# Two layers of attention and experts on one chip: the first transfers put in another order, dummy matmuls on a bf16 tile, and new orders for every engine

## The chip, the cores and the metric

The kernel runs on the 8 cores of one Trainium2 chip; each core works on two of the 16 batches and nothing is exchanged between cores. The metric is the device time in microseconds of the slowest core, and a kernel's time is the median over its runs. Engines are named PE (TensorE; PEld are its weight loads), ACT (ScalarE), DVE (VectorE), POOL (GpSimd) and SP (SyncE, which issues most DMAs).

## The reference

```python
def reference(x, w_q, w_k, w_v, w_o, Wq, Wk, Wv, Wpost, Wr, Wg, Wu, Wd, Sg, Su, Sd):
    x = x + attn_a(layernorm(x), w_q, w_k, w_v, w_o)     # causal, 16 heads of 64
    x = x + ffn(layernorm(x), Wr, Wg, Wu, Wd, Sg, Su, Sd)
    x = x + attn_b(layernorm(x), Wq, Wk, Wv, Wpost)      # not causal, gelu ahead of Wpost, adds its input
    x = x + ffn(layernorm(x), Wr, Wg, Wu, Wd, Sg, Su, Sd)
    return x                                             # x is (16, 256, 128), float32

def ffn(x, ...):
    shared = silu(x @ Sg) * (x @ Su) @ Sd
    probs = softmax(x @ Wr)                              # 16 experts, the best 2 kept
    return shared + sum(cw[e] * (silu(x @ Wg[e]) * (x @ Wu[e]) @ Wd[e]) for e in range(16))
```

## The kernel before, in words

A core holds two batches of 256 tokens of 128 numbers each. They go through eight stages: attention of the first layer for batch 0 and 1 (stages 0 and 1), experts (2 and 3), attention of the second layer (4 and 5), experts (6 and 7). Stages of the two batches are interleaved, so that one batch's matmuls cover the other's softmax or router.

A stage begins on DVE with `stats` (BN_STATS, BN_AGGR), `eps`, then POOL's `pow` (the inverse root), DVE's `norm` (xn, L845), and PE's `x_t` (L635), two transposes of xn into a bank; ACT's `x_hi` and DVE's `x_lo` split the transposed tokens into a high and a low part. Products that need precision take three passes, high by high, high by low and low by high (`three`, L613 to L615), at fp32r. Attention works in pairs of heads: `qk` (queries and keys of a pair), ACT's copy `qk_hi`, `scores` (L682), DVE's `max`, ACT's `exp`, DVE's `rec`, POOL's `scale`, PE's `turn` (transposes of the probabilities, L694), DVE's `take_turn` (the copy into probs_t, L888), `av` (L708), ACT's `heads`, and `out` (L721), which adds up in one bank for the whole stage until DVE's `add` (L896) puts it on x. An expert stage has `logits`, eight `router` and three `cw_split` steps on DVE with one `router_exp` on ACT between, `cw_t` (the transposes of the routing weights, L752), ACT's `take_cw`, then for each of nine blocks `gate_up`, ACT's `silu`, DVE's `hidden`, `spread` (L773), DVE's `weigh` and `down`. The number behind a step's name is its stage, head, pair or block.

The first four `qk` of all are done in one plain f32 product (`qk` for n < PLAIN, L659) from the raw weights and the unsplit tokens xt_full, so that they don't wait for the splitting of the weights.

The order of every engine's steps is written out by hand in the table ORDER, and with each PE step the PSUM banks (0 to 7) that it fills; a step first waits for what last used its bank (`wait_bank`). All semaphore counts follow from these orders. `fill:n` in PE's order is n transposes of the identity into bank 7 (`fill`, L606 to L610), whose result nobody reads; the table has 31 of them ahead of x_t:0 and 6 between the second and third plain qk.

The first layer's weights come in six pieces of 128x512 f32 (0 to 3 queries and keys in turn, 4 and 5 values), each with a semaphore of its own: SP issues the first tokens, pieces 4, 5, 3 and the second tokens (L410 to L413), ACT pieces 0, 1, 2 (L502 to L503). ACT's `a_hi` and DVE's `a_lo` split a piece. Later weights are loaded by SP behind waits on PE's progress.

Of the kernel before, what the change touches and what calls it, by code (L numbers as in the profile page):

```python
# [7 lines left out]
BF16 = mybir.dt.bfloat16  # L8
# [35 lines left out]
        v:2=6 qk:4=1 qk:5=4 v:3=5 qk:7=2 v:0=6 x_t:1=7 turn:0=0 qk:6=4 turn:3=3 turn:2=0 scores:5=7,1 scores:4=5,4
        turn:1=0 v:6=1 qk:9=6 turn:5=5 qk:8=4 qk:10=0 turn:4=3 turn:7=7 turn:6=2 av:0=1 scores:6=4,7 scores:7=2,3
        scores:8=5,1 scores:9=7,6 turn:8=3 turn:11=2 qk:12=0 turn:10=3 av:2=4 av:1=6 av:3=7 turn:13=4 turn:9=5
        qk:11=2 out:0=6 out:3 out:1 turn:12=5 v:5=7 turn:15=3 out:2 turn:14=0 scores:11=4,1 scores:12=5,2
        scores:10=0,7 av:5=4 av:6=3 av:7=1 av:4=7 turn:18=3 out:5 turn:16=4 turn:17=0 out:6 out:7 turn:19=7 out:4
        turn:22=1 qk:15=5 qk:13=2 v:7=6 turn:23=7 qk:14=5 v:4=3 x_t:2=1 turn:20=6 scores:15=2,0 scores:13=7,4
        scores:14=1,5 turn:21=3 logits:0=0 gate_up:1=6 gate_up:2=2 av:9=5 av:11=7 av:10=4 av:8=0 turn:25=1  # L50
        gate_up:4=3 gate_up:3=5 turn:24=6 gate_up:5=1 gate_up:0=7 gate_up:6=0 gate_up:7=4 turn:27=6 turn:30=7
        out:10=5 out:8 turn:26=2 turn:28=1 out:11 out:9 turn:29=7 turn:31=2 cw_t:0=6 av:12=3 av:15=2 av:13=6 av:14=7
        out:12 spread:5=4 spread:3=3 spread:4=1 out:13 out:15 out:14 spread:8=0 gate_up:8=6 spread:2=7 spread:6=2
        spread:7=3 down:0=1 down:4 down:5 spread:1=4 down:3 down:2 down:1 x_t:3=5 down:6 down:7 down:8 gate_up:9=7
        logits:1=2 gate_up:11=4 gate_up:10=3 gate_up:14=6 gate_up:13=0 gate_up:15=5 x_t:4=1 gate_up:12=2 gate_up:17=7
        cw_t:1=3 gate_up:16=4 spread:10=0 qk:17=1 spread:11=3 spread:15=5 spread:13=2 qk:16=0 spread:12=6 qk:18=5
        v:8=3 scores:17=2,1 scores:16=7,0 scores:18=3,5 qk:20=4 spread:17=1 qk:19=6 down:10=0 down:11 spread:16=1
        down:15 down:13 spread:14=7 down:17 scores:19=6,4 scores:20=2,7 turn:32=1 qk:21=5 down:14 down:9 down:16
        down:12 turn:34=3 turn:35=6 turn:33=2 qk:23=1 v:11=0 qk:22=4 turn:37=5 x_t:5=7 v:10=6 scores:21=0,3
        scores:22=4,2 turn:36=6 v:9=5 qk:25=7 qk:26=3 turn:38=0 qk:24=5 v:15=1 turn:39=4 scores:23=0,6 scores:24=5,2  # L60
        av:17=7 av:18=3 av:16=7 turn:43=4 turn:41=0 qk:27=7 turn:45=3 v:12=1 turn:40=0 turn:44=3 scores:26=6,7
        scores:25=0,2 scores:27=4,5 av:20=1 av:19=3 turn:42=7 turn:47=6 qk:29=1 qk:28=2 turn:46=7 qk:30=0 v:14=6
        v:13=5 turn:50=7 av:23=4 av:21=3 av:22=2 scores:28=1,0 scores:29=5,4 turn:54=3 turn:51=2 turn:48=6 out:21=7
        qk:31=3 out:16 out:19 turn:49=6 turn:55=1 out:23 out:18 out:17 out:22 turn:53=4 out:20 turn:52=6
        scores:31=3,5 scores:30=2,0 av:25=1 av:26=4 av:24=7 av:27=6 x_t:6=2 turn:57=0 turn:59=4 turn:58=3 turn:60=6
        logits:2=2 gate_up:19=5 gate_up:23=4 turn:61=0 gate_up:18=2 turn:63=6 turn:62=3 turn:56=0 gate_up:20=7
        av:30=1 av:29=6 av:31=0 av:28=3 cw_t:2=5 gate_up:21=2 out:24=0 out:30 out:25 out:31 out:27 spread:21=1
        spread:19=3 spread:20=5 spread:23=6 out:28 out:26 spread:22=7 out:29 gate_up:24=2 gate_up:22=5 gate_up:26=1
        gate_up:25=3 down:21=4 spread:26=0 x_t:7=5 down:18 spread:25=2 spread:24=6 down:19 logits:3=5 gate_up:27=6
        gate_up:28=1 gate_up:30=7 down:20 gate_up:29=3 down:24 down:22 gate_up:32=5 gate_up:31=2 cw_t:3=0 down:25  # L70
        gate_up:33=1 down:26 spread:29=6 spread:31=3 down:23 spread:30=7 spread:28=0 spread:33=2 down:27=1
        gate_up:35=7 down:30 spread:35=0 gate_up:34=4 spread:32=6 spread:34=5 down:31 down:33 down:29 down:32 down:28
# [2 lines left out]
        x_full:0 a_hi:0 x_hi:0 a_hi:1 a_hi:4 qk_hi:1 a_hi:2 qk_hi:0 a_hi:5 qk_hi:2 a_hi:3 qk_hi:3 exp:0 exp:1 exp:3
        take_v:1 take_v:2 exp:7 exp:2 qk_hi:5 exp:5 x_hi:1 qk_hi:4 take_v:3 qk_hi:6 exp:6 take_v:0 exp:4 exp:11 exp:8
        qk_hi:7 take_v:6 qk_hi:8 exp:10 exp:9 heads:0 qk_hi:9 e_hi:1 e_hi:4 qk_hi:10 exp:13 exp:15 exp:14 heads:2
        exp:12 heads:1 exp:18 heads:3 qk_hi:12 b_hi:2.0 exp:19 exp:17 qk_hi:11 b_hi:1.0 take_v:5 e_hi:2 exp:16
        b_hi:1.1 e_hi:3 exp:22 heads:6 heads:5 heads:4 exp:23 heads:7 b_hi:0.1 e_hi:0 exp:25 exp:20 qk_hi:15 exp:21
        take_v:7 qk_hi:13 b_hi:2.1 x_hi:2 qk_hi:14 take_v:4 b_hi:0.0 exp:24 exp:30 exp:31 exp:26 silu:1 exp:28 exp:27  # L80
        heads:9 router_exp:0 exp:29 heads:11 heads:8 heads:10 silu:3 silu:0 silu:2 silu:5 silu:7 silu:4 take_cw:0
        heads:12 silu:6 heads:13 heads:14 heads:15 silu:8 x_hi:3 silu:9 router_exp:1 silu:10 silu:11 silu:13 silu:12
        x_hi:4 silu:15 take_cw:1 silu:14 silu:16 qk_hi:17 silu:17 qk_hi:16 qk_hi:18 take_v:8 exp:35 exp:33 qk_hi:20
        qk_hi:19 exp:32 exp:34 exp:37 exp:36 exp:38 exp:40 exp:39 qk_hi:21 exp:41 qk_hi:23 take_v:11 qk_hi:22 x_hi:5
        take_v:10 exp:43 exp:42 take_v:9 exp:44 qk_hi:25 qk_hi:24 exp:45 qk_hi:26 heads:17 exp:46 heads:16 heads:18
        take_v:15 qk_hi:27 exp:47 exp:49 exp:48 take_v:12 exp:53 exp:52 heads:20 exp:51 exp:50 exp:55 qk_hi:29 exp:54
        qk_hi:28 heads:19 qk_hi:30 gelu:2.1 take_v:13 heads:23 heads:21 heads:22 take_v:14 gelu:2.0 gelu:2.3 gelu:2.2
        exp:56 qk_hi:31 exp:59 exp:58 exp:57 exp:60 exp:61 heads:26 exp:62 x_hi:6 heads:27 exp:63 router_exp:2
        silu:19 gelu:3.1 heads:24 heads:25 silu:18 heads:31 gelu:3.0 heads:30 gelu:3.3 heads:28 take_cw:2 silu:21
        silu:20 heads:29 gelu:3.2 silu:23 silu:22 silu:24 silu:25 x_hi:7 silu:26 silu:27 router_exp:3 silu:28 silu:30  # L90
        silu:29 silu:32 take_cw:3 silu:31 silu:33 silu:35 silu:34""",
    "dve": """
# [952 lines left out]
```

## Time and profile before

| what | us |
|---|---|
| time, median of 3 runs | 195.27 (193.86 to 195.28) |
| profiled execution: span of the slowest core (its time is listed by the span alone) | 192.2 |
| spans of the 8 cores in it | 190.8 to 192.2 |
| PE busy | 186.2 |
| DVE busy | 151.4 |
| ACT busy | 132.3 |
| POOL busy | 81.1 |

The span reaches from the first to the last instruction of the program on a core; the time has what lies around it as well. Busy times are unions of an engine's instructions; matmuls overlap, as the next enters while the one before drains, so that a matmul's duration (some 0.27 us and more) is longer than the step from one start to the next. Idle times in brackets are those of the engine just before a row, with what ended them.

### The profile page before, as it was taken

What the parts mean: (1) busy time and instruction counts of PE and PEld (TensorE: products, weight loads), DVE (VectorE), ACT (ScalarE), POOL (GpSimd) and SP (SyncE); (2) the same over time, 40 slices, a digit from 0 to 9 for tenths busy, and PEclk for the clock granted to TensorE, in tenths of its full rate; (3) what the DMA queues carried; (4) which work ended last, traced back from release to release, by engine and by line L of the source; (5) the groups of instructions that cost most, each with busy time, mean ns of one, the idle gap of its engine ahead of it and who ended that gap; (6) DMA issues with size and microseconds to landing.
All of it is one profiled execution on the core that took longest, in us unless ns stands there. A gap on an engine that the chain in (4) does not pass through costs nothing.

```text
span 192.2 us, 5041 instructions; the slowest of 8 cores (190.8 to 192.2 us)
## 1 busy us (share of the span) xinstructions
PE 186.2 (97%) x1637; PEld 166.2 (86%) x1637; DVE 151.4 (79%) x536; ACT 132.3 (69%) x424; POOL 81.1 (42%) x122
## 2 busy tenths in 40 slices
PE   6999999999999989999999999999999999999994
PEld 6888897897968988999999988788799697999994
DVE  0369878879998795789999898897499889478681
ACT  3289999999987934024799867799986672853320
POOL 5104776688971862110028265737912780010000
PEclk9999999999999999999999999999999999999999
DMA  5903094370000000000000000000000000000010
GB/s 142 209 31 107 18 334 105 131 232 6 0 2 3 0 0 5 0 3 0 0 3 2 5 0 0 3 0 0 3 2 3 2 0 3 0 3 0 2 30 28
DMA packets 2617, 6.82 MB, mean 35 GB/s; under 512 B 416, under 2 KB 928, under 8 KB 2464
## 3 DMA queue, kind: packets, MB, share of 16 engines
q1 hardware_dynamic: 2160, 5.71, 10.2%
q10 hardware_dynamic: 432, 0.79, 1.6%
...
HBM read 6.23 MB, written 0.26 MB: 34 GB/s over the span
## 4 chain that ended last, share of the span: by engine, by line
PE 79%; issue 9%; DVE 5%; POOL 3%; ACT 1%; POOLq 0%; DVEq 0%
PE bank L682 13%; PE bank L721 12%; PE bank L694 11%; PE bank L708 10%; PE bank L613 9%; PE bank L615 8%; PE bank L614 8%; PE bank L610 4%; POOL probs L483 3%; PE bank L659 2%; PE bank L773 2%; DVE probs_t L888 1%; PE bank L635 1%; DVE xn L845 1%; ACT probs L555 1%
## 5 line engine op out<-in xcount | busy, mean ns | idle before, releaser
L483 POOL TENSOR_TENSOR probs<-probs,rec 128x512 f32<-128x512 f32 x32 | 32.5, 1040 | 31.2 <-DVE rec L881 31.1
L488 POOL TENSOR_TENSOR probs<-probs,rec 128x128 f32<-128x128 f32 x64 | 33.4, 551 | 26.0 <-DVE rec L881 25.9
L888 DVE COPY probs_t<-bank 128x384 f32<-128x384 f32 (+1 forms) x64 | 38.3, 615 | 5.4 <-PE bank L694 5.3
L555 ACT ACTIVATE probs<-bank,negmax 128x256 f32<-128x256 f32 x64 | 29.7, 485 | 5.9 <-DVE negmax L866 5.2
L694 PE MATMUL bank<-ident,probs 128*128 128x128 f32 x224 | 32.2, 276 | 0.5 <-DVE probs_t L888 0.5
L555 ACT ACTIVATE probs<-probs,negmax 128x128 f32<-128x128 f32 x64 | 28.4, 453 | 1.4 <-DVE negmax L874 1.4
L694 PEld LDWEIGHTS bank<-ident,probs 128*128 128x128 f32 x224 | 25.2, 141 | 4.5 <-issue 1.7
L708 PE MATMUL bank<-probs_t,values 128*64 128x256 f32 (+1 forms) x256 | 26.6, 357 | 0.1
L595 ACT ACTIVATE silu_s<-bank 128x256 f32<-128x256 f32 x31 | 11.4, 384 | 20.1 <-DVE raw_e L977 11.3
L708 PEld LDWEIGHTS bank<-probs_t,values 128*64 128x64 f32 x256 | 16.8, 137 | 8.2 <-issue 1.2
L866 DVE TENSOR_REDUCE negmax<-bank 128x2 f32<-128x512 f32 x32 | 20.8, 679 | 2.5 <-PE bank L682 2.5
L613 PE MATMUL bank<-xt_hi,e_hi 128*128 128x256 f32 x72 | 21.7, 301 | 0.0
L615 PE MATMUL bank<-xt_hi,e_lo 128*128 128x256 f32 x72 | 20.2, 281 | 0.0
L614 PE MATMUL bank<-xt_lo,e_hi 128*128 128x256 f32 x72 | 20.2, 281 | 0.0
L471 POOL TENSOR_TENSOR root<-var,minus_half 128x2 f32<-128x2 f32 x8 | 6.0, 751 | 32.9 <-DVE var L836 32.8
L874 DVE CUSTOM_DVE_ANT_0 probs<-bank,masks 128x128 f32<-128x128 f32 x64 | 19.4, 349 | 0.4 <-PE bank L682 0.3
L721 PE MATMUL bank<-raw_e 128*128 128x128 f32 x144 | 19.1, 276 | 0.0
L721 PEld LDWEIGHTS bank<-raw_e 128*128 128x128 f32 x144 | 17.6, 191 | 0.2
L613 PE MATMUL bank<-xt_hi,w_hi 128*128 128x256 f32 x56 | 17.1, 305 | 0.0
L721 PE MATMUL bank<-raw_o,cat 128*128 128x128 f32 x128 | 16.9, 276 | 0.0
L563 ACT ACTIVATE cat<-bank 128x256 f32<-128x256 f32 x32 | 11.4, 382 | 6.8 <-PE bank L708 6.8
L615 PE MATMUL bank<-xt_hi,w_lo 128*128 128x256 f32 x56 | 15.8, 282 | 0.0
...
## 6 DMA issues: line engine op xcount, KB each, us to landing
...
```

The source lines that it names most:

```text
L483: last = eng.tensor_tensor(probs[:, h % PROBS, :, :], probs[:, h % PROBS, :, :], rec[:, h % PROBS, :].unsqueeze(2).to_broadcast([P, TILES, ...
L488: last = eng.tensor_tensor(part, part, rec[:, h % PROBS, t:t + 1].to_broadcast([P, (t + 1) * P]), ALU.mult)
L555: last = eng.activation(probs[:, h % PROBS, t, 0:keys], scored, ACT.Exp, scale=-1.0 if causal else 1.0, bias=negmax[:, h % PROBS, t:t + 1] ...
L613: eng.matmul(dst, a_hi, b_hi, start=True, stop=False)
L614: eng.matmul(dst, a_hi, b_lo, start=False, stop=False)
L615: return eng.matmul(dst, a_lo, b_hi, start=False, stop=True)
L682: last = eng.matmul(bank_of(*user)[:, t * SEQ:t * SEQ + keys], a[rows, n % QK, 0, t * P:(t + 1) * P], b[rows, n % QK, 1, 0:keys], start=(i ...
L694: last = eng.transpose(bank_of("turn", h)[:, turned_at(not layer, k, q)], probs[:, h % PROBS, q, k * P:(k + 1) * P], ident[:, :])
L708: last = eng.matmul(bank_of("av", n)[DH * g:DH * g + DH, q0 * P:SEQ], values[:, u % 2, k, (h % HEADS) * DH:(h % HEADS + 1) * DH], probs_t[ ...
L721: made = eng.matmul(bank_of("sum", stage)[:, t * P:(t + 1) * P], parts[:, t * P:(t + 1) * P], weights, start=first and t == 0, stop=last, ...
L866: last = eng.tensor_reduce(negmax[:, h % PROBS, :], bank[:, :].rearrange("p (t k) -> p t k", t=TILES), AX.X, ALU.max, negate=True)
L888: eng.tensor_copy(probs_t[:, h % TURNS, 0:cols], bank_of("turn", h)[:, 0:cols]).then_inc(turn_taken, 1)
```

## The change

Four things. The first weight pieces are issued in another order and on other queues: ACT issues 0 and 4, SP 1, 5 and 2, then the second tokens, then 3. The dummies are matmuls of 128x256 on a new bf16 tile of zeros, `idle`, which DVE clears first of all; PE waits for that instead of POOL's identity, which each `fill` now waits for at its end. The order has `fill:25` and `fill:4`, both ahead of x_t:0. And ORDER is new for all four engines, banks included.

```diff
     "pe": """
-        fill:31 x_t:0=0 qk:1=1 qk:3=2 fill:6 qk:0=3 qk:2=4 scores:0=5,6 scores:1=7,1 scores:2=3,0 scores:3=4,5 v:1=2
+        fill:25 fill:4 x_t:0=2 qk:0=4 qk:1=7 qk:2=2 scores:0=6,4 scores:1=1,5 scores:2=7,3 qk:3=6 v:2=0 v:0=1 v:1=5
...
+        idle = sb("idle", [P, SEQ], BF16)
...
+        idle_made = sem("idle_made")
...
         def _(eng):
             eng.dma_start(x_flat[:, 0:TILES * P], x_in[0]).then_inc(loaded_x[0], 16)
-            for j in (4, 5, 3):
+            for j in (1, 5, 2):
                 load_piece(eng, j)
             eng.dma_start(x_flat[:, TILES * P:2 * TILES * P], x_in[1]).then_inc(loaded_x[1], 16)
+            load_piece(eng, 3)
...
         @block.scalar
         def _(eng):
-            for j in (0, 1, 2):
+            for j in (0, 4):
                 load_piece(eng, j)
...
         @block.tensor
         def _(eng):
-            eng.wait_ge(consts, IDENT)
+            eng.wait_ge(idle_made, 1)
 
             def fill(count):
 
                 for _ in range(count):
-                    eng.transpose(banks[7][:, 0:P], ident[:, :], ident[:, :])
+                    eng.matmul(banks[7][:, 0:SEQ], idle[:, 0:P], idle[:, :], start=True, stop=True)
+                eng.wait_ge(consts, IDENT)
...
         @block.vector
         def _(eng):
+            eng.memset(idle[:, :], 0.0).then_inc(idle_made, 1)
```

PE's first rows before, from the dummies (L610) over x_t:0 (L635), the plain qk (L659: qk:1, qk:3, six dummies, qk:0, qk:2) to the first scores (L682):

```order
L610 MATMUL bank7<-ident 128x128 x31
L635 MATMUL bank0<-ident,xn 128x128 x2
L659 MATMUL bank1<-xt_full,raw_w 128x256 x2
L659 MATMUL bank2<-xt_full,raw_w 128x256 x2
L610 MATMUL bank7<-ident 128x128 x6
L659 MATMUL bank3<-xt_full,raw_w 128x256 x2
L659 MATMUL bank4<-xt_full,raw_w 128x256 x2
L682 MATMUL bank5<-qk_full 128x128
```

And now (all lines are some numbers higher; L612 are the dummies, L638 x_t:0, L662 qk:0, qk:1, qk:2, L685 the scores):

```order
L612 MATMUL bank7<-idle 128x256 x29
L638 MATMUL bank2<-ident,xn 128x128 x2
L662 MATMUL bank4<-xt_full,raw_w 128x256 x2
L662 MATMUL bank7<-xt_full,raw_w 128x256 x2
L662 MATMUL bank2<-xt_full,raw_w 128x256 x2
L685 MATMUL bank6<-qk_full 128x128
```

The six dummies between the plain qk are gone, three qk stand ahead of the scores instead of four, and the third fills the bank of x_t:0.

DVE before, from the addition that ends stage 0 (`add:0`, L896) to the xn of stage 2 (`norm:2`, L845); L888 are take_turn:19, 18 and 22:

```order
L896 TENSOR_TENSOR x<-x,bank6 128x256
L888 COPY probs_t<-bank7 128x384
L827 BN_STATS stats<-x 128x6 x2
L831 BN_AGGR moments<-stats 128x2 x2
L881 RECIPROCAL rec<-sums 128x2
L836 TENSOR_SCALAR var<-moments 128x2
L888 COPY probs_t<-bank3 128x384
L881 RECIPROCAL rec<-sums 128x2
L888 COPY probs_t<-bank1 128x384
L845 TENSOR_SCALAR xn<-x,moments,root 128x128 x2
```

And now, from e_lo:0 (L821) on; L892 are take_turn:18, 20, 19, 22 and 23:

```order
L821 TENSOR_TENSOR e_lo<-raw_e,e_hi 128x640
L900 TENSOR_TENSOR x<-x,bank4 128x256
L885 RECIPROCAL rec<-sums 128x2 x2
L892 COPY probs_t<-bank3 128x384
L892 COPY probs_t<-bank0 128x384
L831 BN_STATS stats<-x 128x6 x2
L835 BN_AGGR moments<-stats 128x2 x2
L840 TENSOR_SCALAR var<-moments 128x2
L892 COPY probs_t<-bank3 128x384
L892 COPY probs_t<-bank2 128x384
L892 COPY probs_t<-bank1 128x384
L849 TENSOR_SCALAR xn<-x,moments,root 128x128 x2
```

Five copies instead of three stand between the addition and xn, the last of them that of turn:23.

PE before, from the last gate_up ahead of `cw_t:0` (L752) on; L694 are turns, L721 outs of stage 1:

```order
L615 MATMUL bank4<-xt_hi,e_lo 128x256
L694 MATMUL bank6<-ident,probs 128x128 x3
L694 MATMUL bank7<-ident,probs 128x128 x3
L721 MATMUL bank5<-raw_o0,cat 128x128 x4
L694 MATMUL bank2<-ident,probs 128x128 x3
L694 MATMUL bank1<-ident,probs 128x128 x3
L721 MATMUL bank5<-raw_o0,cat 128x128 x4
L694 MATMUL bank7<-ident,probs 128x128 x3
L694 MATMUL bank2<-ident,probs 128x128 x3
L752 MATMUL bank6<-ident,cw_parts 128x128 x2
```

And now (L697 turns, L616 to L618 gate_up, L755 cw_t:0):

```order
L697 MATMUL bank4<-ident,probs 128x128 x3
L616 MATMUL bank3<-xt_hi,e_hi 128x256
L617 MATMUL bank3<-xt_lo,e_hi 128x256
L618 MATMUL bank3<-xt_hi,e_lo 128x256
L616 MATMUL bank3<-xt_hi,e_hi 128x256
L617 MATMUL bank3<-xt_lo,e_hi 128x256
L618 MATMUL bank3<-xt_hi,e_lo 128x256
L697 MATMUL bank2<-ident,probs 128x128 x3
L755 MATMUL bank6<-ident,cw_parts 128x128 x2
```

The two turns that filled bank 7 one after the other (turn:30 and turn:29) now fill banks 3 and 4. Between logits:0 and cw_t:0 stood 8 gate_up, 4 av, 8 turns and 4 outs; now there are 6 gate_up, 5 turns and 2 outs. Between x_t:2 and logits:0 stood 2 turns and 3 scores; now 4 av, a scores, a turn, 2 outs and a gate_up. Between the last out of stage 0 and x_t:2 stood 2 turns, 3 qk and 2 v; now 5 turns, a v, 2 qk and 2 scores. Ahead of x_t:3, behind the last out of stage 1, stood a gate_up, 5 spreads and 6 downs; now a gate_up, 2 spreads and 6 downs. Ahead of x_t:4, behind the last down of stage 2, 6 gate_up and logits; now 4 and logits. Ahead of x_t:7, behind the last out of stage 5, 4 gate_up, a down and a spread; now 3 gate_up and 3 downs.

## Rows read from the trace of the kernel before

**Rows 1.** Busy time by stretch, of all engines.

```profile
core 7: us, PE busy (x) PEld busy (x) DVE busy (x) ACT busy (x) POOL busy (x), PEclk, DMA share, GB/s
0.00:8.68 8.68, 6.68 (x34) 6.44 (x34) 1.51 (x7) 1.92 (x4) 3.48 (x13) 1.00 0.74 162
8.68:13.00 4.32, 4.32 (x24) 3.58 (x24) 2.23 (x4) 3.55 (x8) 0.00 (x0) 1.00 0.27 99
13.00:50.00 37.00, 36.98 (x339) 31.81 (x338) 32.30 (x159) 35.89 (x126) 25.21 (x46) 1.00 0.39 121
...
73.00:172.00 99.00, 99.00 (x913) 88.23 (x913) 82.42 (x235) 68.68 (x213) 37.28 (x40) 1.00 0.01 2
...
189.60:192.20 2.60, 0.00 (x0) 0.00 (x0) 0.42 (x1) 0.00 (x0) 0.00 (x0) 0.91 0.15 50
sum 192.20, PE 186.20 PEld 166.20 DVE 151.40 ACT 132.31 POOL 81.05; mean PE 18.62 PEld 16.62 DVE 15.14 ACT 13.23 POOL 8.11
```

**Rows 2.** Timeline of all engines, the first 13 us: start, duration, engine, line, form, count.

```profile
0.75 1.36 ACTq L399 DMA_DIRECT2D raw_w<-in_attn_a  x3
...
1.47 0.31 POOL L453 MEMSET masks<- 128x256 bf16 x1
...
1.53 6.46 PE L610 MATMUL bank<-ident 128*128 128x128 f32 x31 [1.53 <-POOL minus_half L452]
...
4.91 0.49 DVE L827 BATCH_NORM_STATS2 stats<-x 128x6 f32<-128x128 f32 x2 [4.91 <-DMA x<-in_x]
...
6.70 0.60 DVE L845 TENSOR_SCALAR xn<-x,moments,root 128x128 f32<-128x128 f32 x2 [0.82 <-POOL root L471]
...
7.82 0.38 PE L635 MATMUL bank<-ident,xn 128*128 128x128 f32 x2
...
8.68 1.99 PE L659 MATMUL bank<-xt_full,raw_w 128*128 128x256 f32 x8 [0.47 <-ACT xt_full L530]
...
10.51 0.82 PE L610 MATMUL bank<-ident 128*128 128x128 f32 x6
...
12.99 1.36 PE L682 MATMUL bank<-qk_full 64*128 64x128 f32 x14
```

**Rows 3.** Timeline around PE's short waits and where one is covered.

```profile
54.63 0.41 PE L635 MATMUL bank<-ident,xn 128*128 128x128 f32 x2 [0.47 <-DVE xn L845]
...
72.00 0.85 PE L694 MATMUL bank<-ident,probs 128*128 128x128 f32 x6 [0.51 <-DVE probs_t L888]
...
171.20 0.28 PE L613 MATMUL bank<-xt_hi,e_hi 128*128 128x256 f32 x1
171.32 0.28 PE L614 MATMUL bank<-xt_lo,e_hi 128*128 128x256 f32 x1
...
172.15 0.60 DVE L845 TENSOR_SCALAR xn<-x,moments,root 128x128 f32<-128x128 f32 x2 [0.47 <-POOL root L471]
...
172.90 0.41 PE L635 MATMUL bank<-ident,xn 128*128 128x128 f32 x2 [0.26 <-DVE xn L845]
```

**Rows 4.** The chain that ended last, in order of time: start, time in chain, what.

```profile
10.67 0.65 PE bank L610 x6
11.33 1.73 PE bank L659 x8
...
65.22 0.33 PE bank L694 x3
```

**Rows 5.** Groups by line and form, PE, 6 to 7 us: busy us, mean ns.

```profile
L610 PE MATMUL bank<-ident 128*128 128x128 f32 x7 | 1.7, 421 | 0.0
```

**Rows 6.** The tile raw_w's transfers in the first 16 us.

```profile
DMA to landing us min/median/max: 4.4/7.3/8.6
```

**Rows 7.** Timeline of DVE: first and last router step of stage 2.

```profile
59.83 0.18 DVE L908 TENSOR_REDUCE top<-bank 128x2 f32<-128x32 f32 x1
...
70.23 0.19 DVE L963 TENSOR_TENSOR cw_parts<-prob_r,cw_parts 128x32 fp32r<-128x32 f32 x1
```

**Rows 8.** Groups by line and form, DVE, whole span: busy us, mean ns.

```profile
L888 DVE COPY probs_t<-bank 128x384 f32<-128x384 f32 x32 | 16.9, 547 | 4.0 <-PE bank L694 4.0
...
L896 DVE TENSOR_TENSOR x<-x,bank 128x256 f32<-128x256 f32 x8 | 3.3, 417 | 3.4 <-PE bank L721 3.4
```

More of the change, by code:

```diff
@@ L42 @@
     "pe": """
-        fill:31 x_t:0=0 qk:1=1 qk:3=2 fill:6 qk:0=3 qk:2=4 scores:0=5,6 scores:1=7,1 scores:2=3,0 scores:3=4,5 v:1=2
[L44 to L72, printed above, removed]
@@ L73 @@
-        down:34 down:35""",
-    "act": """
[L75 to L91, printed above, removed]
@@ new lines @@
+        v:3=2 qk:4=4 turn:1=7 turn:0=3 scores:3=6,0 scores:4=5,4 qk:5=7 qk:6=2 qk:7=1 turn:3=0 x_t:1=7 turn:2=5
+        scores:5=6,3 scores:6=2,4 av:1=5 turn:4=0 turn:5=7 qk:9=6 qk:8=1 turn:7=0 turn:6=3 scores:7=4,5 av:2=6 av:0=7
+        av:3=3 turn:11=2 qk:10=5 v:6=0 turn:9=2 scores:8=6,7 scores:9=4,3 turn:13=1 turn:10=7 qk:13=2 qk:11=5 turn:14=4
+        turn:8=0 qk:12=7 v:5=4 turn:15=1 turn:12=5 scores:10=0,6 av:5=3 av:4=1 av:7=5 av:6=6 scores:11=0,7
+        scores:12=5,2 turn:17=6 out:0=4 turn:16=0 out:2 out:3 turn:21=7 out:1 out:4 out:6 out:7 v:7=5 out:5 turn:18=3
@@ new lines @@
+        v:4=6 turn:20=0 turn:22=2 turn:19=3 qk:15=4 qk:14=5 turn:23=1 scores:15=6,0 scores:13=5,4 x_t:2=2 av:10=3
+        av:8=6 av:11=1 av:9=3 scores:14=6,5 turn:24=3 out:9=7 gate_up:1=2 out:11 logits:0=1 out:8 gate_up:3=4 turn:31=5
+        gate_up:5=1 turn:30=3 gate_up:0=5 out:10 turn:25=6 gate_up:2=2 gate_up:4=0 turn:29=4 gate_up:7=3 turn:27=2
+        cw_t:0=6 turn:26=1 gate_up:6=5 turn:28=6 spread:4=1 av:12=2 av:15=0 av:13=1 av:14=4 spread:7=3 spread:1=2
+        out:15 spread:3=4 spread:5=6 spread:6=0 out:14 out:13 out:12 gate_up:8=0 spread:2=5 down:1=1 spread:8=3 down:4
@@ new lines @@
+        down:5 down:7 down:0 down:6 x_t:3=7 down:3 down:8 down:2 logits:1=4 gate_up:9=0 gate_up:10=3 gate_up:11=2
+        gate_up:12=4 x_t:4=5 gate_up:13=7 gate_up:15=0 gate_up:14=2 qk:17=1 qk:16=7 qk:18=3 cw_t:1=4 gate_up:17=6 v:8=5
+        spread:15=2 spread:14=7 spread:13=0 spread:17=4 gate_up:16=1 scores:16=5,6 spread:16=4 spread:12=2 down:14=0
+        down:15 spread:10=7 qk:19=3 down:9 scores:17=5,1 scores:18=7,4 scores:19=3,6 spread:11=2 down:13 down:12
+        down:16 down:17 qk:20=1 turn:32=2 down:10 down:11 qk:21=5 qk:22=1 turn:33=0 scores:20=6,3 v:10=7 qk:23=4
@@ new lines @@
+        turn:34=2 v:11=0 turn:35=7 v:9=3 scores:21=5,1 scores:22=0,4 x_t:5=6 turn:36=2 turn:37=7 turn:39=3 qk:24=6
+        v:15=1 turn:38=2 qk:25=0 av:17=3 av:18=7 scores:23=4,1 scores:24=0,7 av:16=3 turn:40=6 turn:41=2 qk:26=5
+        qk:27=1 turn:44=4 turn:45=2 turn:43=6 v:12=3 scores:26=5,7 scores:27=4,1 scores:25=0,6 av:20=3 av:19=7 qk:29=5
+        turn:42=6 turn:47=2 qk:30=7 qk:28=3 turn:49=6 turn:46=5 av:21=0 av:22=1 av:23=5 scores:28=2,0 scores:29=7,3
+        out:18=5 out:20 out:19 out:22 turn:50=1 out:16 turn:51=6 out:21 out:23 out:17 turn:48=1 turn:54=7 qk:31=6
@@ new lines @@
+        v:13=3 turn:52=0 v:14=4 turn:53=2 turn:57=5 x_t:6=1 scores:30=7,0 scores:31=6,3 turn:55=2 logits:2=1 av:24=4
+        av:26=0 av:25=2 av:27=4 turn:61=1 gate_up:22=5 turn:60=7 gate_up:18=2 turn:56=3 turn:59=1 gate_up:19=0
+        turn:63=6 turn:62=4 gate_up:20=7 turn:58=3 av:28=6 av:30=2 av:29=1 av:31=3 out:27=7 cw_t:2=6 gate_up:21=0
+        out:25 spread:19=4 spread:20=1 spread:21=3 spread:22=6 out:24 out:30 out:28 spread:25=5 out:29 out:31 out:26
+        gate_up:26=6 gate_up:24=3 gate_up:23=1 down:21=4 down:20 down:22 x_t:7=2 spread:23=3 gate_up:25=0 down:19
@@ new lines @@
+    "pool": """
+        const:0 pow:0 const:1 scale:1 scale:0 const:2 pow:1 scale:2 scale:3 scale:4 scale:5 scale:7 scale:6 scale:11
+        const:3 scale:9 scale:10 scale:13 scale:14 scale:8 scale:15 scale:12 scale:17 scale:16 scale:21 scale:20
+        scale:18 scale:19 scale:22 scale:24 scale:23 pow:2 scale:31 scale:30 scale:25 scale:26 scale:29 scale:27
+        scale:28 b_low:2.0 b_low:2.1 pow:3 pow:4 residual:4 scale:32 scale:33 scale:34 scale:35 pow:5 scale:37 scale:39
+        scale:36 scale:38 scale:41 scale:40 scale:45 scale:44 scale:43 scale:42 scale:49 scale:46 scale:47 scale:51
+        scale:50 scale:48 scale:54 scale:53 residual:5 scale:52 scale:55 scale:57 pow:6 scale:58 scale:56 scale:61
+        scale:60 scale:59 scale:63 scale:62 pow:7""",
```

92 lines of the change are left out of this document (53 added, 39 removed).

## The prediction

> **What bounds the kernel now.** I read the page first, then the table of busy time by stretch, since a busy share hides waits [rows 1]. The slowest core's span is 192.20 us, and TensorE (PE) is busy for 186.20 of them. The execution behind the page is listed by its span alone, so I make the sum on that span and carry the 3.07 us between it and the median of 195.27 over unchanged. About what a measurement of this kernel can tell from no change is 1%, 1.95 us.
>
> From 73 to 172 us PE is busy for 99.00 of 99.00 us and from 13 to 50 for 36.98 of 37.00; ScalarE (ACT) is nearly as full there, 35.89 of 37.00. What PE idles lies in three places: 2.00 us of the first 8.68, about 1.2 us in short waits, and 2.60 us behind its last matmul, where the last addition and the store stand, which the change leaves alone. PE's work after the start stays the same, so the change can win only at the start and in the short waits.
>
> The timeline of the start [rows 2] shows the first. Tokens land at 4.91, DVE and POOL normalise them until 6.70 + 0.60 = 7.30, and the transpose x_t:0 starts at 7.82 because 31 dummies ahead of it, begun at 1.53, are only then through. Then come two projections (8.68), six more dummies (10.51), two projections, and the first scores (12.99). From there on PE hardly stops, so what is saved ahead of it is saved at the end, as long as ACT and DVE keep up. The timeline of PE has the short waits [rows 3]: 0.47 ahead of x_t:2 at 54.63 (on xn), 0.51 ahead of the turn at 72.00 (on a copy of probs_t), 0.26 ahead of x_t:7 at 172.90: 1.24 together.
>
> **The dummies.** Of 31 + 6 transposes, 25 + 4 matmuls of 128x256 on the bf16 tile are left, all 29 ahead of x_t:0; they need a DVE memset, not POOL's identity. DVE waits for tokens until 4.91, so the memset (nearest row: POOL's bf16 one of the same shape, 0.31) costs nothing [rows 2]. PE can begin at about 1.0 instead of 1.53, an estimate: engines issue their first DMA at 0.75, and the memset and a hand-over follow.
>
> A bf16 128x256 matmul is not in the trace. From below and above: one pass over 256 columns of fp32r starts 171.32 - 171.20 = 0.12 after the one before [rows 3], a plain f32 one, 8 in 1.73, 0.22 [rows 4]. At the start all go slower: 31 transposes took 6.46 us [rows 2], 0.21 each, but six took 0.65 at 10.67, 0.11 each [rows 4]: a factor of two, the chip's lower level of 1.2 GHz against 2.4. A transpose still lasts 421 ns at 6 to 7 us [rows 5], and x_t:0's two together 0.38, or 0.27 + 0.11 [rows 2]; so on this core the clock rose between 6.8 and 7.8, after nearly 6 us of dummies (the table's column of granted clock reads 1.00 there too; I go by the instructions). A dummy thus costs 0.24 at the lower level (0.43 at worst) and 0.12 at the higher. 29 at 0.43 end at 1.0 + 12.5 = 13.5, which would make x_t:0 5.7 us late. I take the nearer row. With a rise at 7.4, (7.4 - 1.0) / 0.24 = 26 dummies are through by then and 3 follow at 0.12, the end at 7.8; with a rise at 6, 20 and 9, the end at 7.1. x_t:0 can't start ahead of 7.30 + 0.15 = 7.45 (0.15 from xn's end, 172.15 + 0.60, to the transpose at 172.90 [rows 3]). So this term is 0 to -0.37; I take -0.3. The Trainium skill (TensorE: Matmul & The Clock Gate, Back-to-back issue gap) gives N/1.2 at the lower level, an estimate of 0.213 for 256 columns; by it the 29 end at 7.2 and the term is -0.37.
>
> The six dummies at 10.51 go, and nothing takes their place: the third projection needs bank 2 back from x_t:0, which the xt_lo subtraction frees while PE is in the first two, and the scores follow three projections instead of four, so that ACT has the first two copied by then: -0.65 [rows 4].
>
> The clock rose on this core although only transposes had run. The Trainium skill (TensorE: Matmul & The Clock Gate, Part 4: PE-mode transpose) says that transposes don't count as busy for the clock. By that rule the 16 plain passes of the projections would have run at the lower level before, and matmuls as dummies would win another 16 x 0.11 = 1.8 us; by the rows they ran at 0.22, as fast as anywhere, and nothing of that is there to be won. The measurement decides; the sum has 0 for it.
>
> **The transfers.** Pieces 1 and 2 go from ACT's queue to SP's, piece 4 the other way, piece 3 behind the second tokens; bytes and issues stay. Landing took 4.4 to 8.6 us, median 7.3 [rows 6]. The first user of a moved piece is the third projection at about 7.45 + 0.86 (x_t:0 to projection, 7.82 to 8.68) + 1.73 = 10.0; piece 1 is issued second on its queue, at some 1.2 (three issues take 1.36 from 0.75 on [rows 2]), and lands at 8.5 by the median, at 9.8 by the longest. So the cost is 0, hidden by two projections; without them it would be up to 1. No gain either: no PE wait before was on a piece.
>
> **Orders and banks.** The kinds and numbers of PE's steps stay, so the price is what happens to waits. From rows a qk, v or gate_up takes 6 x 0.12 = 0.72, a turn 0.33, an out or down 4 x 0.11 = 0.44 [rows 3, 4], a scores or av about 0.7 (14 of 16 matmuls in 1.36 [rows 2]). x_t:2: behind its last out stood 3 qk, 2 v and 2 turns, 4.3 us; now 2 qk, v, 5 turns and 2 scores, 5.2. But DVE's normalise now stands behind the copy of turn:23, which has two scores, 1.4 us, of PE work after it, where the turn's end 0.27, the copy 0.55 [rows 8], xn 0.60 and the hand-over 0.15 make 1.6. So some 0.2 stays: -0.25. The turn at 72.00 waited for another turn's copy from the same bank; that pair is parted, but cw_t:0 now follows logits:0 by 6 gate_up, 5 turns and 2 outs, 6.9 us, instead of 13.0 and can meet the router's chain: -0.51 + 0.3 = -0.2. x_t:7 has 3.5 us of cover as before: 0. x_t:3 and x_t:4 go from 4.0 and 5.0 to 3.6 and 3.5; from statistics to transpose takes 7.45 - 4.91 = 2.54, with the addition's 0.42 [rows 8] and the last matmul's 0.27 that is 3.2, just covered: +0.15 for these and for places I haven't worked out. Together -0.3; bounds -1.24 and, by rival C, +3.2.
>
> **Sum.** -0.3 - 0.65 - 0.3 = -1.25: span 190.95, time 194.0.
>
> **The rivals.**
> (A) All short waits go: -0.37 - 0.65 - 1.24 = -2.26, and with each wait the 0.16 of drain that shows beside it, 0.5: 192.5 to 193.0. For it: the old order runs 99 us without a wait; against: tighter covers at x_t:3, x_t:4 and cw_t:0.
> (B) ACT absorbs the start: where it is full, PE ahead of it only waits. Then ACT's own earlier start, 0.3, and 0.1 are left: 194.9. Against: ACT idles 0.77 of the 4.32 us from 8.68 to 13 and 1.11 from 13 to 50 [rows 1].
> (C) Slower, by the router's chain: from the maximum of logits:0 (59.83) to the last cw_split (70.23 + 0.19) took 10.6 us [rows 7], on DVE among copies, maxima and products. cw_t:0 now has 6.9. If the chain stays as long, PE waits 3.7 there: 192.2 - 0.95 - 0.25 - 0.51 + 3.7 = 194.2, time 197.3. It decides from 8.6 us on, where its wait eats the 1.7 won. Against: x_t:2 to logits:0 grows from 2 turns and 3 scores, 2.8 us, to 4 av, scores, turn, 2 outs and gate_up, 5.4 us, so most maxima and exponentials are through by then; I expect 7 to 8.
> (D) The clock falls back. If it rises early, the dummies end near 6 and PE stands, but for two transposes, until 8.3. At the lower level again for as long as at first, 5.9 us, half of it lost, that costs 2.9: 196.9. Against: the pause of 0.47 at 8.68 left the passes after it at 0.22. The Trainium skill (TensorE: Matmul & The Clock Gate, HAM oscillation — how this bites in real kernels) says that TensorE idling between bursts goes back to its lower level; the short pauses here don't show it.
> (E) The change doesn't do what it says: zeros in bf16 don't raise the clock. The projections and first scores, 5 us, then take twice as long: +4, 198.
>
> **How the numbers follow.** Forecast 0.46, A 0.20, B 0.20, C 0.08, D 0.04, E 0.02. The forecast's own range is 193.1 to 194.8. Faster by over 1% (under 193.32): all of A and a sixth of the forecast, 0.28. Slower by over 1% (over 197.22): half of C, a third of D, E, 0.07, raised to 0.10 for a wait I haven't seen. The rest, 0.62, is within 1%. The range that holds 8 in 10 leaves out the lowest of A and most of C, D and E: 192.3 to 196.4.
>
> **What would show it.** Right: x_t:0 at 7.3 to 7.5 on the slowest core; dummies 0.21 to 0.24 apart, then half; the first scores at some 10.9 instead of 12.99; from there on under 1 us of PE waits. Wrong: dummies through only after 7.6; a PE wait of over 0.5 us at cw_t:0 or just ahead of it (C); the projections' passes more than 0.22 apart (D, E); scores early, but work level with the old order's by 50 us (B).

## The result, and the profile after

The changed kernel took 197.83 and 198.79 us, the kernel before beside it 193.43 to 195.28 (median 194.56): a ratio of 1.020 [1.011, 1.029]. That is slower by over 1%, and above the predicted range. (Here and below, executions in which cores of a die ran at a clock under 0.9 are left out, with that die's cores where cores are counted, and a ratio leaves out as well those over 1.5% above their kernel's fastest, so that it can miss executions in which one core's clock fell.)

The profiled execution is the one of 198.79. The list of cores, with the span and the mean granted clock of each, first:

```profile
core: us from the first to the last instruction, mean granted TensorE clock
core 0: 196.9 us, clock 0.982
core 1: 192.3 us, clock 1.000
...
core 6: 194.3 us, clock 0.991
core 7: 192.9 us, clock 1.000
```

Two cores stand out, and they are the two whose clock is below 0.995. The other six have 191.5 to 192.9, against 190.8 to 192.2 for the eight before. So two things must be told apart: what the change does to a core whose clock holds, and why it falls on others.

The start on core 1, where it holds, from the timeline of all engines (start, duration, engine, line, form, count, idle before):

```profile
1.06 5.10 PE L612 MATMUL bank<-idle 128*128 128x256 bf16 x29 [1.06 <-DVE idle L796]
...
4.30 0.49 DVE L831 BATCH_NORM_STATS2 stats<-x 128x6 f32<-128x128 f32 x2 [3.30 <-DMA x<-in_x]
...
5.36 0.70 POOL L473 TENSOR_TENSOR root<-var,minus_half 128x2 f32<-128x2 f32 x1 [3.14 <-DVE var L840]
6.00 0.95 POOL L460 MEMSET select<- 128x1024 f32 x1
6.09 1.59 DVE L849 TENSOR_SCALAR xn<-x,moments,root 128x128 f32<-128x128 f32 x2 [0.82 <-POOL root L473]
6.89 0.52 POOL L461 MEMSET cw_parts<- 128x512 f32 x1
...
7.83 0.41 PE L638 MATMUL bank<-ident,xn 128*128 128x128 f32 x2 [1.67 <-DVE xn L849]
...
8.71 2.86 PE L662 MATMUL bank<-xt_full,raw_w 128*128 128x256 f32 x12 [0.47 <-ACT xt_full L532]
...
11.49 1.69 PE L685 MATMUL bank<-qk_full 64*128 64x128 f32 x18
```

The dummies are through at 6.16, earlier than predicted, but xn takes 1.59 us for its two instructions instead of 0.60 [rows 2], beside POOL's MEMSETs of `select` and `cw_parts`. It begins 1.79 after the statistics, as before (6.70 - 4.91), but from the statistics to the transpose it is now 7.83 - 4.30 = 3.53, where the prediction had counted on 7.45 - 4.91 = 2.54. PE stands still for 1.67.

Core 0, PE alone, and the same core's busy time by stretch (PE, PEld, DVE, ACT, POOL, granted clock, DMA share, GB/s):

```profile
1.06 5.45 PE L612 MATMUL bank<-idle 128*128 128x256 bf16 x29 [1.06 <-DVE idle L796]
10.04 0.66 PE L638 MATMUL bank<-ident,xn 128*128 128x128 f32 x2 [3.53 <-DVE xn L849]
11.17 5.06 PE L662 MATMUL bank<-xt_full,raw_w 128*128 128x256 f32 x12 [0.47 <-ACT xt_full L532]
16.16 1.03 PE L685 MATMUL bank<-qk_full 64*128 64x128 f32 x10
```

```profile
0.00:8.80 8.80, 5.45 (x29) 3.84 (x29) 1.57 (x8) 1.49 (x2) 2.53 (x11) 1.00 0.65 96
8.80:15.60 6.80, 5.09 (x13) 3.82 (x14) 2.72 (x5) 2.90 (x7) 0.95 (x3) 0.50 0.51 146
15.60:18.00 2.40, 2.40 (x25) 1.97 (x25) 1.56 (x8) 1.80 (x4) 0.00 (x0) 0.99 0.00 0
```

Here the tokens landed late, at 6.5, and PE stood still for 3.53 us. Then the granted clock is 0.50, the lower level of 1.2 GHz, for 6.8 us: the twelve passes of the three projections take 5.06 us instead of 2.86.

PE's waits by releaser on core 1 (us in total, times, longest), to be held against the three short waits of before [rows 3]:

```profile
PE bank L638 <- DVE xn L849: 1.7, 1, 1.7
PE bank L612 <- DVE idle L796: 1.1, 1, 1.1
PE bank L755 <- DVE cw_parts L967: 0.9, 1, 0.9
PE bank L662 <- ACT xt_full L532: 0.5, 1, 0.5
PE bank L616 <- ACT probs L557: 0.5, 1, 0.5
PE bank L685 <- DVE probs_t L892: 0.2, 1, 0.2
```

None of the three is left (xn has one wait, that of the start), and 0.9, 0.5 and 0.2 have come: 1.6 in place of the 1.24 that went. The 0.9 is at `cw_t:0`. DVE's last product of the router there, POOL's work beside it and the transpose, from the timelines of the three engines:

```profile
69.37 2.50 POOL L497 TENSOR_TENSOR w_lo<-raw_w,w_hi 128x512 fp32r<-128x512 f32 x2
...
69.59 1.10 DVE L967 TENSOR_TENSOR cw_parts<-prob_r,cw_parts 128x32 fp32r<-128x32 f32 x1
...
70.83 0.41 PE L755 MATMUL bank<-ident,cw_parts 128*128 128x128 f32 x2 [0.90 <-DVE cw_parts L967]
```

A product of 128x32 took 1.10 us, as against 0.19 before [rows 7], and it begins inside, and ends with, the first of POOL's two subtractions (1.25 each, the first to about 70.6). In both places a DVE instruction whose tiles all lie in SBUF grows beside a POOL one, and in both the POOL order had changed: `const:1` (the MEMSETs) was ahead of `pow:0` and is now behind it, and `b_low:2.0` and `2.1` (the subtractions) now stand together after `scale:28`, at the end of the router's chain of stage 2. The prediction read one of POOL's rows, a MEMSET for its length [rows 2], and nothing of POOL's order.

The sum on the slowest core: its span grew by 196.9 - 192.2 = 4.7 us. The transpose x_t:0 starts at 10.04 instead of 7.82, 2.22 later: the tokens landed 1.60 later (6.51 against 4.91), xn takes 0.99 longer, and 0.37 that x_t:0 had waited for dummies is gone. From there to the last matmul's end it is 184.30 instead of 181.77 (core 7 before), 2.5 more; on core 1 that stretch takes 181.82 with the same waits of PE, so these 2.5 are put down to the clock. Whether the late tokens come of the change isn't shown: such landings occur with either order of the transfers, as the runs below show. On core 6 tokens landed at 4.99 and the clock fell all the same; its span is 194.3.

### The profile page after: what moved, and what is told of

Read it like the earlier page. It is cut to its first block, busy times and chain, and to the rows that moved or that the text cites. A ratio compares the mean times of both kernels' runs of the same rounds, so it can differ in the third digit from the quotient of the medians.

```text
span 196.9 us, 5028 instructions; the slowest of 8 cores (191.5 to 196.9 us)
## 1 busy us (share of the span) xinstructions
PE 187.6 (95%) x1629; PEld 164.3 (83%) x1629; DVE 155.9 (79%) x538; ACT 133.9 (68%) x424; POOL 78.6 (40%) x122
## 4 chain that ended last, share of the span: by engine, by line
PE 86%; DVE 6%; DMA 3%; ACT 2%; issue 2%; POOL 0%; DVEq 0%; ACTq 0%
PE bank L724 15%; PE bank L711 13%; PE bank L685 13%; PE bank L697 11%; PE bank L616 9%; PE bank L618 9%; PE bank L617 9%; PE bank L662 3%; DMA x<-in_x 3%; PE bank L776 2%; DVE xn L849 1%; DVE probs_t L892 1%; PE bank L638 1%; ACT probs L557 1%; ACT L557 1%
## 5 line engine op out<-in xcount | busy, mean ns | idle before, releaser
L490 POOL TENSOR_TENSOR probs<-probs,rec 128x128 f32<-128x128 f32 x64 | 31.6, 525 | 28.7 <-DVE rec L885 28.6
L892 DVE COPY probs_t<-bank 128x384 f32<-128x384 f32 (+1 forms) x64 | 38.6, 615 | 4.9 <-PE bank L697 4.6
L697 PE MATMUL bank<-ident,probs 128*128 128x128 f32 x224 | 32.3, 275 | 0.0
L697 PEld LDWEIGHTS bank<-ident,probs 128*128 128x128 f32 x224 | 25.5, 140 | 3.3 <-issue 1.8
L597 ACT ACTIVATE silu_s<-bank 128x256 f32<-128x256 f32 x30 | 10.9, 383 | 17.2 <-PE bank L618 10.6
L616 PE MATMUL bank<-xt_hi,e_hi 128*128 128x256 f32 x72 | 22.2, 308 | 0.0
L618 PE MATMUL bank<-xt_hi,e_lo 128*128 128x256 f32 x72 | 20.3, 282 | 0.0
L616 PE MATMUL bank<-xt_hi,w_hi 128*128 128x256 f32 x56 | 17.0, 303 | 0.0
L724 PEld LDWEIGHTS bank<-raw_o,cat 128*128 128x128 f32 x128 | 15.7, 191 | 0.6 <-issue 0.4
L618 PE MATMUL bank<-xt_hi,w_lo 128*128 128x256 f32 x56 | 15.8, 282 | 0.0
```

What stands on the lines that cost most here:

```text
L490: last = eng.tensor_tensor(part, part, rec[:, h % PROBS, t:t + 1].to_broadcast([P, (t + 1) * P]), ALU.mult)
L616: eng.matmul(dst, a_hi, b_hi, start=True, stop=False)
L618: return eng.matmul(dst, a_lo, b_hi, start=False, stop=True)
L697: last = eng.transpose(bank_of("turn", h)[:, turned_at(not layer, k, q)], probs[:, h % PROBS, q, k * P:(k + 1) * P], ident[:, :])
L724: made = eng.matmul(bank_of("sum", stage)[:, t * P:(t + 1) * P], parts[:, t * P:(t + 1) * P], weights, start=first and t == 0, stop=last, ...
L892: eng.tensor_copy(probs_t[:, h % TURNS, 0:cols], bank_of("turn", h)[:, 0:cols]).then_inc(turn_taken, 1)
```

## The experiments

Two theories. T1: POOL's instructions hold up DVE's beside them; at the start that makes xn late, PE pauses behind its dummies for longer, and the pause lets the clock fall. T2: the new orders, the bf16 dummies or the transfers do it in themselves. In the measurements below, "x_t:0 to the end" is from the start of the first transpose to the end of PE's last matmul, and a core "fell" when its mean granted clock is below 0.996, counted over all runs of a kernel. In the changed kernel 6 of 24 cores fell; in the kernel before, beside the three batches, 4 of 244, 6 of 152 and 3 of 152. A core that fell in the changed kernel has a span of 193.8 us or more, the others 191.3 to 192.9.

**The constants back.** The changed kernel, with one pair swapped in POOL's order:

```diff
-        const:0 pow:0 const:1 scale:1
+        const:0 const:1 pow:0 scale:1
```

> The changed kernel with POOL's zeroing of select, cw_parts and prob_w put back ahead of the first inverse root, as before the change. Theory 1 (POOL's write beside DVE's first xn holds DVE up): from the first statistics to the end of xn 2.4 us instead of 3.4, the two xn about 0.35 each instead of 1.3 to 1.5; every core some 1.0 us shorter, PE's pause between dummies and x_t:0 1.0 shorter, and the clock falls back on fewer cores; time 193 to 196. Rival 2 (xn is long for another reason, such as the transfers landing at that time): xn stays at 1.6 and nothing changes. Rival 3 (only the orders behind x_t:0 matter): xn is shorter, but the span stays, since the wait ahead of cw_t:0 takes it up.

It gave a ratio of 1.001 [0.994, 1.008] to the kernel before, 1 of 52 cores fell, and x_t:0 to the end stayed at 181.8. Core 1 in its timeline:

```profile
4.53 0.49 DVE L831 BATCH_NORM_STATS2 stats<-x 128x6 f32<-128x128 f32 x2 [3.53 <-DMA x<-in_x]
...
6.32 0.60 DVE L849 TENSOR_SCALAR xn<-x,moments,root 128x128 f32<-128x128 f32 x2 [0.82 <-POOL root L473]
...
7.07 0.41 PE L638 MATMUL bank<-ident,xn 128*128 128x128 f32 x2 [1.38 <-DVE xn L849]
```

xn takes 0.60 again, and the transpose comes 2.54 after the statistics instead of 3.53 (2.45 before, on the cores where xn and not the dummies held it up). With one pair of POOL steps swapped, the loss of 2% is gone, within what four executions can tell.

**More dummies.** The changed kernel with `fill:25 fill:24`, so that PE doesn't pause, xn left slow.

> The changed kernel with 25 + 24 dummies instead of 25 + 4, so that PE hardly pauses ahead of x_t:0. Theory 1's second half (the pause lets the clock fall): mean clock 0.999 or 1.000 on all cores of undisturbed runs, where the changed kernel had cores at 0.991 and 0.982; the spread between cores shrinks to 2 us and the time is near 195 to 196, the slowest core being one whose tokens land late or whose clock rises late. Rival 4 (the fall comes from zeros or bf16 in the dummies, or from chance): cores at 0.991 or less appear as often as without the extra dummies.

1.005 [1.001, 1.008]; 3 of 80 cores fell, in two executions of 198.34 and 198.97 that stand outside the ratio; spans of the profiled run 192.4 to 193.6. Core 1 from the timelines of PE and DVE:

```profile
1.06 7.29 PE L612 MATMUL bank<-idle 128*128 128x256 bf16 x49 [1.06 <-DVE idle L796]
...
5.40 1.59 DVE L849 TENSOR_SCALAR xn<-x,moments,root 128x128 f32<-128x128 f32 x2 [0.82 <-POOL root L473]
...
8.18 0.38 PE L638 MATMUL bank<-ident,xn 128*128 128x128 f32 x2
```

PE now runs on dummies up to x_t:0, which starts at 8.0 to 9.2, while xn still takes 1.47 to 1.59. So most of the falls go without the slow xn going: it is the pause that lets the clock fall. The price is a late x_t:0. What happened on the three cores wasn't profiled.

**The late constants in the old order.** The kernel before, with `const:0 pow:0 const:1`.

> The kernel before with one edit: POOL's zeroing of select, cw_parts and prob_w behind the first inverse root, as in the changed kernel. Theory 1: from the first statistics to the end of xn 3.4 us instead of 2.4, x_t:0 bound by xn on every core, the slowest core 0.5 to 1.0 us later and the rest of the kernel the same 181.8 us from x_t:0 to PE's end; time 195 to 196, ratio about 1.004. Rival 2: xn stays at 0.60 and the time stays.

1.004 [0.998, 1.010]; 5 of 72 fell, against 4 of 244 of the kernel before, and two executions with one such core (198.05 and 198.55) stand outside the ratio. Core 1, and PE on core 6, whose tokens landed at 5.7:

```profile
5.94 0.95 POOL L458 MEMSET select<- 128x1024 f32 x1
6.03 1.59 DVE L845 TENSOR_SCALAR xn<-x,moments,root 128x128 f32<-128x128 f32 x2 [0.82 <-POOL root L471]
```

```profile
1.53 4.93 PE L610 MATMUL bank<-ident 128*128 128x128 f32 x31 [1.53 <-POOL minus_half L452]
9.04 0.44 PE L635 MATMUL bank<-ident,xn 128*128 128x128 f32 x2 [2.58 <-DVE xn L845]
9.95 2.68 PE L659 MATMUL bank<-xt_full,raw_w 128*128 128x256 f32 x8 [0.47 <-ACT xt_full L530]
12.43 1.48 PE L610 MATMUL bank<-ident 128*128 128x128 f32 x6
```

The slow xn needs neither the new dummies nor the new orders of the other engines: 1.47 to 1.59 here too. With 31 transposes as dummies, the pause ahead of x_t:0 is 0 to 1.25 on seven cores, and there the loss is small. On core 6 PE pauses for 2.58 and the clock falls (0.50 from 11.1 to 14.5; six dummies take 1.48 instead of 0.82 [rows 2]).

**The six dummies.** The kernel before without `fill:6`.

> The kernel before without its six dummies between the plain projections, nothing else. If PE bounds everything behind x_t:0, as the prediction had it: 0.65 us less, x_t:0 to PE's end 181.1. Rival (ACT or DVE bound it soon after, so that an early PE only waits): the scores start 0.65 earlier, but x_t:2 and PE's end stand as before, 181.8 behind x_t:0.

0.995 [0.990, 0.9995], x_t:0 to the end 181.0 to 181.1 on six of the eight cores, which is some 0.75 less than the 181.8 before. The other two, 182.0 and 183.9, waited 0.57 and 1.33 for a weight piece. The term of -0.65 was right, and a little small. In the changed kernel the same stretch has 181.82: its orders and waits ate that, +0.75. Only a quarter of a microsecond of this is waiting. From x_t:0 to the end PE is busy for 179.7 on cores 1 and 7 of the changed kernel and for 179.2 on cores 2 and 6 here, with 1600 matmuls in each: the same work takes half a microsecond longer in the new order, and no run shows why.

**The transfers.** The kernel before with the new order of its first transfers.

> The kernel before with the changed order and queues of the first transfers alone. Theory (the transfers are worth nothing here): first tokens land at 3.6 to 4.9 on most cores as before, x_t:0 to PE's end 181.8, time within 0.3% of before. Rival 4 (the new order makes tokens or pieces land later): tokens over 5.5 on one core or more in most profiles and a PE wait on a piece in the projections; 0.5 to 2 us longer.

The ratio of 0.996 [0.991, 1.001] is that of the five executions in which no core fell. In each of the other seven one did (196.88 to 199.42), 7 of 96 cores against 6 of 152; the median of all twelve is 196.93, against 195.69 for the 19 of the kernel before. On five of the profiled cores x_t:0 to the end is 181.7 to 181.8; core 3, with 182.66, waited 0.79 for a weight piece. Tokens landed by 4.5 on most cores, at 6.3 and 6.9 on two. The later of these is core 4:

```profile
1.53 4.92 PE L611 MATMUL bank<-ident 128*128 128x128 f32 x31 [1.53 <-POOL minus_half L453]
9.36 0.44 PE L636 MATMUL bank<-ident,xn 128*128 128x128 f32 x2 [2.90 <-DVE xn L846]
```

PE idled 2.90 between the dummies and x_t:0 and the clock fell, though xn took 0.60: a late landing does it too. Tokens that land late on a core also occur with the old order, at 6.0 in the run without the six dummies. So a harm of the new transfers is neither shown nor excluded.

**The bf16 dummies in the old order.** The kernel before with the bf16 dummies and without the six, 25 + 4 and 25 + 11 of them.

> The kernel before, its orders and transfers kept, with the changed dummies: 25 + 4 bf16 matmuls on the zeroed tile ahead of x_t:0, none between the projections; POOL's constants stay early. Theory 1: x_t:0 0.15 behind xn on every core whose clock rises in time, 181.05 from there to PE's end as without the six dummies; undisturbed cores 189.7 to 191.0, the slowest at some 191, time 193.0 to 193.5, ratio 0.993; a core at 0.991 in fewer than one of ten. Rival 4 (bf16 zeros in themselves let the clock fall): cores at 0.991 as often as in the changed kernel, two of eight.

> As the one with 29 dummies on the old orders, but with 25 + 11. Theory 1: PE's pause ahead of x_t:0 0.8 us shorter, hardly any core at 0.991; on cores whose clock rises late x_t:0 stands up to 0.5 later behind the dummies; time equal to the one with 29 within 0.3%, fewer runs over 195. Rival: x_t:0 is bound by dummies on most cores and the time is 0.5 us longer.

With 29 only one run could be compared (196.63, with one fallen core), so there is no ratio; 3 of 28 cores fell, and the others have a median span of 191.0. With 36 the ratio is 0.997 [0.992, 1.001], and 2 of 80 fell. In both x_t:0 to the end is 181.1 to 181.4. The zeros do raise the clock, and PE's first 29 dummies are done by 5.7 to 7.3; but with so few PE pauses when tokens are late.

**The splits, first attempt.** The changed kernel with its constants early and the two splits each behind a root:

```diff
-        scale:28 b_low:2.0 b_low:2.1 pow:3 pow:4
+        scale:28 pow:3 b_low:2.0 pow:4 b_low:2.1
```

> The changed kernel with POOL's constants early again and, in POOL's order, the two low parts of the second value weights moved from just behind scale:28 (where they ran beside the last cw_split of stage 2) to behind the inverse roots of stages 3 and 4. Theory 1b (DVE's small products with two inputs from SBUF stand while POOL works on SBUF): the last cw_split 0.2 us instead of 1.10, the PE wait of 0.9 ahead of cw_t:0 at most 0.2, x_t:0 to PE's end 181.0 instead of 181.84. Rival 5 (the router's chain is late for its length alone, as rival C of the prediction had it): the last cw_split waits elsewhere, cw_t:0 starts 63.0 behind x_t:0 as before and 181.8 stays.

No ratio came of it, but four cores can be read for their times. Core 1, around cw_t:0 and around x_t:3:

```profile
68.60 0.18 DVE L967 TENSOR_TENSOR cw_parts<-prob_r,cw_parts 128x32 fp32r<-128x32 f32 x1
...
68.92 0.41 PE L755 MATMUL bank<-ident,cw_parts 128*128 128x128 f32 x2
...
78.33 1.27 POOL L497 TENSOR_TENSOR w_lo<-raw_w,w_hi 128x512 fp32r<-128x512 f32 x1
78.41 1.54 DVE L849 TENSOR_SCALAR xn<-x,moments,root 128x128 f32<-128x128 f32 x2
...
80.09 0.41 PE L638 MATMUL bank<-ident,xn 128*128 128x128 f32 x2 [0.33 <-DVE xn L849]
```

The product takes 0.18 and the wait at cw_t:0 is gone: 62.1 after x_t:0 instead of 63.0. But each split, right behind a root, now runs beside the xn that this root releases, and the two xn take 1.54 and 1.55; at x_t:3 and x_t:4 PE waits 0.33 and 0.45, and x_t:0 to the end is 182.05. I had not expected that half: the same fault, made anew in another place. On core 5 of this run, outside those four, the tokens landed at 8.2, PE paused 4.88 ahead of x_t:0 and the clock fell (0.50 from 10.9 to 14.3), with xn at 0.60.

**The splits, second attempt.** Both behind the roots and the residual of stage 4, once xn is done, and 25 + 11 dummies; beside it on the same chip the same kernel without that move.

```diff
-        scale:28 b_low:2.0 b_low:2.1 pow:3 pow:4 residual:4
+        scale:28 pow:3 pow:4 residual:4 b_low:2.0 b_low:2.1
```

> The changed kernel with POOL's second block of constants ahead of its first root again and 25 + 11 dummies instead of 25 + 4. Theory (the late xn and the pause behind the dummies are what made the start slow and the clock fall): xn takes 0.60 us for its two instructions, dummies end at 6 to 7.5, x_t:0 to the last matmul stays 181.8, no core's clock falls back but for one whose tokens land late, spans 190.5 to 192.5, time 193.5 to 195 (the same run with 29 dummies gave 193.6 to 196.4). Rival (the new orders themselves make the clock fall): falls on several cores per execution as in the changed kernel, spans of 194 and more on these.

> As the run with 25 + 11 dummies and the early constants, but POOL's two w_lo splits (b_low:2.0 and 2.1) come behind the roots of stages 3 and 4 and the residual of stage 4, instead of beside the router's products of stage 2. Theory (POOL's tensor operations hold up DVE's ones on tiles in SBUF that run beside them): the router's last products and cw_parts take 0.19 us again, cw_t:0 comes 62.1 after x_t:0 instead of 63.0, both later xn keep 0.60 (beside a split they took 1.54 where the splits stood right behind the roots), and x_t:0 to the last matmul is 181.0 to 181.3, 0.5 to 0.8 less than with the splits early; a part may come back as a wait at cw_t:1, whose products now run beside the splits. Rival (the wait at cw_t:0 is the length of the router's chain, whatever POOL does): cw_t:0 at 63.0 and 181.8 as before.

With the dummies alone: 1.000 [0.995, 1.005], 1 of 68 cores fell, x_t:0 to the end 181.8. On one core the tokens landed at 6.0; PE paused 0.60 and the clock held. With the splits moved as well: 0.994 [0.989, 0.9996] (193.25 to 193.48 us, 3 of 60 fell), and x_t:0 to the end 180.9. Two more executions, 196.23 and 196.25, each with one fallen core, stand outside this ratio. It is ahead of the changed kernel and of its neighbour, by the 0.9 that the wait at cw_t:0 had, and hardly of the kernel before, which without its six dummies is level with it (0.995). Core 1 from the timelines of POOL, DVE and PE:

```profile
69.64 0.18 DVE L967 TENSOR_TENSOR cw_parts<-prob_r,cw_parts 128x32 fp32r<-128x32 f32 x1
...
69.96 0.41 PE L755 MATMUL bank<-ident,cw_parts 128*128 128x128 f32 x2
...
79.45 0.60 DVE L849 TENSOR_SCALAR xn<-x,moments,root 128x128 f32<-128x128 f32 x2
...
84.64 0.61 DVE L849 TENSOR_SCALAR xn<-x,moments,root 128x128 f32<-128x128 f32 x2
...
86.02 2.54 POOL L497 TENSOR_TENSOR w_lo<-raw_w,w_hi 128x512 fp32r<-128x512 f32 x2
```

Product and xn both have their old lengths, no new wait came at cw_t:1, and PE's waits on this core behind x_t:0 are those of the changed kernel without the 0.9. T1 holds, in both places. T2 falls for the orders: with three of POOL's steps moved and seven dummies more, they are level with the old ones or slightly ahead, and 1 of 68 and 3 of 60 cores fell. For the transfers and the smaller number of dummies, 7 of 96 and 3 of 28 are too few to exclude a share in the falls.

## Why the prediction was wrong

The forecast was 194.0, no change to speak of, and 0.10 for slower by over 1%. Two of its steps failed, the time of x_t:0 and the term for the orders, each by about 1 us on a core whose clock held: core 7, whose tokens landed at 4.88 (4.91 before), has x_t:0 at 8.41 instead of 7.5, and 181.82 behind it instead of 180.8. The falls came on top, by a rival that had 0.04. By its own steps:

- **The dummies** (-0.3, bounds 0 to -0.37). This is the first step that failed. Their own price was over-estimated: they start at 1.06, as said, run 0.21 apart at the lower level instead of the 0.24 taken, and the clock rises at 3.8 to 5.8 on these cores, so they end at 5.7 to 6.7 and not at 7.1 to 7.8. What failed is that the step took 7.30 + 0.15, the earliest time for x_t:0, from the xn of before: that 7.30 was DVE's and POOL's time, taken as unchanged, while POOL's order had `const:1` moved behind `pow:0`. xn took 0.99 us longer for that, and instead of -0.3 the step was worth some +0.6 with tokens at the same time (8.41 - 7.82). The step named the move of the dummies from POOL's identity to a DVE memset, but nothing of POOL's order.
- **Rival D**, the clock falling back, had been drawn in full: dummies through near 6, PE standing until 8.3, half speed, up to 2.9 us. That is what happened on cores 0 and 6, where it cost 2.5 and 1.4 (184.30 and 183.24 from x_t:0 to the end, against 181.82). Its chance of 0.04 was too low: one pause of 0.47 had left the passes at 0.22, but a pause of half a microsecond says little of one of 2 to 3.5, and the pauses were longer than D's own (from near 6 to 7.45), by the late xn and, on core 0, the late tokens. And as a kernel's time is that of its slowest core, a fall on one core of eight is enough: both executions of the changed kernel had two.
- **The six dummies** (-0.65): right, some 0.75 measured alone.
- **The transfers** (0): right within what can be told; no PE wait in the changed kernel is on a piece, on any core. That nothing could be gained was read from one profile: in three other runs with the old engine orders PE waited 0.4 to 1.3 for a piece, on four of 24 cores.
- **Orders and banks** (-0.3): the second step that failed. The three short waits went, as the terms said or more. But three others came, and the sum of this term was +0.75. About 0.5 of it is no wait at all: that the same steps cost the same in any order, which the term set out from, didn't hold. The largest wait, 0.90 at cw_t:0, stands where rival C put its wait, and for the cause that C named only in part: what lengthened the router's chain at its end was not DVE's queue but POOL's splits beside it (its last product 1.10 instead of 0.19). With these moved the term is 180.9 - 181.05 = -0.15.

The change's own worth, then: without the falls, its cores have a median span of 192.3 against 191.8, half a microsecond worse; the rest of the 2% is the falls and, on core 0, the late tokens.

What stays open is which pauses make the clock fall. On core 7 of the changed kernel PE waited longer than on core 6 and kept its clock:

```profile
8.41 0.41 PE L638 MATMUL bank<-ident,xn 128*128 128x128 f32 x2 [2.68 <-DVE xn L849]
```

```profile
8.52 0.41 PE L638 MATMUL bank<-ident,xn 128*128 128x128 f32 x2 [2.00 <-DVE xn L849]
```

The first is core 7 (granted clock 1.000), the second core 6, which fell at 8.8. The length alone doesn't decide it, and no run here separates what does.
